# Two conditioned attention layers: inputs laid out by partition, loads from two engines, bias rows spread by products, and a new order of the steps

## The diff under test

Host side, x, the weights and the output are stored by partition, so that each partition's part of a transfer is one run; the two wide weight arrays become three arrays per layer. ScalarE issues five of the loads ahead of its first work, SyncE the others. The bias rows are loaded into partition 0 alone (5 KB); TensorE multiplies a column of ones by them, one row to 128 partitions, into three PSUM banks, and ScalarE copies these to `row_bc`. The steps of all stages and their banks are laid out anew: TensorE does layer 0's projections of all tiles first, `mask1` stands at step 30 on VectorE, and layer 1 begins after the last `out0`.

```diff
@@ START
-        x_t0=(6, 27, 31, 34),
-        k0=(11, 48, 52, 73),
-        qv0=(19, 38, 61, 113),
-        cond=28,
-        qk_t=(45, 81, 98, 138),
-        att0=(56, 94, 107, 145),
-        y0=(69, 105, 122, 155),
-        film0=85,
-        film_t0=101,
-        y_t0=(104, 132, 158, 197),
-        out0=(125, 149, 177, 224),
-        x_t1=(153, 180, 218, 244),
-        k1=(164, 194, 234, 251),
-        q1=(167, 189, 241, 253),
-        film1=171,
-        scores0=(182, 211, 256, 262),
-        film_t1=188,
-        scores1=(199, 206, 259, 265),
-        v1=(202, 221, 245, 278),
-        probs_t=(216, 237, 273, 281),
-        y1=(228, 269, 286, 292),
-        stats1=(248, 284, 300, 312),
-        y_t1=(290, 298, 314, 322),
-        out1=(304, 316, 325, 329),
+        rows=(3,),
+        x_t0=(7, 23, 26, 31),
+        k0=(16, 38, 42, 45),
+        qv0=(17, 39, 46, 47),
+        cond=(32,),
+        qk_t=(82, 85, 98, 102),
+        att0=(93, 97, 110, 119),
+        y0=(105, 107, 130, 137),
+        film0=(118,),
+        film_t0=(129,),
+        y_t0=(126, 135, 156, 164),
+        out0=(162, 165, 180, 183),
+        x_t1=(184, 189, 204, 212),
+        k1=(205, 206, 225, 227),
+        q1=(199, 201, 223, 224),
+        film1=(166,),
+        scores0=(217, 220, 243, 247),
+        film_t1=(190,),
+        scores1=(221, 222, 248, 249),
+        v1=(213, 251, 272, 273),
+        probs_t=(239, 246, 266, 270),
+        y1=(256, 265, 283, 286),
+        stats1=(279, 287, 297, 309),
+        y_t1=(291, 307, 312, 321),
+        out1=(314, 325, 326, 331),
...
-        mask0=3,
-        z_norm=(5, 15, 16, 24),
-        k0_max=(20, 55, 59, 82),
-        q0=(29, 57, 72, 123),
-        v0=(39, 62, 86, 128),
-        mask1=42,
-        att0=(66, 99, 115, 150),
-        x1=(131, 154, 181, 230),
-        k1=(169, 201, 240, 254),
+        z_norm=(5, 20, 24, 27),
+        k0_max=(21, 52, 64, 67),
+        q0=(57, 60, 76, 88),
+        v0=(69, 71, 86, 94),
+        mask1=(30,),
+        att0=(101, 103, 121, 131),
+        x1=(167, 171, 187, 193),
+        k1=(211, 215, 240, 242),
...
-        w = [sb(f"w{n}_sb", [P, HALVES, 4 * D]) for n in range(2)]
+        wk, wqv, wo = ([sb(f"{n}{layer}_sb", [P, HALVES, width]) for layer in range(2)] for n, width in (("wk", D), ("wqv", 2 * D), ("wo", D)))
+        ones_row = y1[0:1, 0, 0, :]
...
-            x_rows = x.rearrange("(t p) d -> p t d", p=P)
-            w_rows = [weights.rearrange("(k p) n -> p k n", p=P) for weights in (w0, w1)]
-            film_rows = [weights.rearrange("(k p) n -> p k n", p=P) for weights in (film_w0, film_w1)]
-
-            def load_weights(layer, at, count, loaded):
-                sp.dma_start(w[layer][:, :, at:at + count], w_rows[layer][:, :, at:at + count]).then_inc(loaded[layer], 16)
-
-            sp.dma_start(x_all[:, 0, :], x_rows[:, 0, :]).then_inc(x_in[0], 16)
+            sp.dma_start(x_all[:, 0, :], x[:, 0, :]).then_inc(x_in[0], 16)
             sp.dma_start(cols[:, :], columns).then_inc(columns_in, 16)
-            sp.dma_start(mask0_i[:, :], mask0.rearrange("s n -> (s n)").unsqueeze(0)).then_inc(mask0_in, 16)
-            load_weights(0, WK, D, wk_in)
-            sp.dma_start(x_all[:, 1:TILES, :], x_rows[:, 1:TILES, :]).then_inc(x_in[1], 16)
-            load_weights(0, WQ, 2 * D, wqv_in)
+            sp.dma_start(x_all[:, 1:TILES, :], x[:, 1:TILES, :]).then_inc(x_in[1], 16)
             sp.dma_start(cond_sb[:, :], cond).then_inc(cond_in, 16)
-            sp.dma_start(row_bc[:, :, :], rows.partition_broadcast(P)).then_inc(rows_in, 16)
-            sp.dma_start(film_w[0][:, :, :], film_rows[0]).then_inc(film_w_in[0], 16)
             sp.dma_start(mask1_add[:, :], mask1.rearrange("s n -> (s n)").partition_broadcast(ONES_K)).then_inc(mask1_in, 16)
             sp.dma_start(mask1_col[:, :], mask1_by_token).then_inc(mask1_col_in, 16)
-            load_weights(0, WO, D, wo_in)
-            load_weights(1, WK, D, wk_in)
-            load_weights(1, WQ, 2 * D, wqv_in)
-            sp.dma_start(film_w[1][:, :, :], film_rows[1]).then_inc(film_w_in[1], 16)
-            load_weights(1, WO, D, wo_in)
-
-
-            out_rows = out.rearrange("(t p) d -> p t d", p=P)
+            sp.dma_start(film_w[0][:, :, :], film_w0).then_inc(film_w_in[0], 16)
+            sp.dma_start(wk[1][:, :, :], wk1).then_inc(wk_in[1], 16)
+            sp.dma_start(wqv[1][:, :, :], wqv1).then_inc(wqv_in[1], 16)
+            sp.dma_start(film_w[1][:, :, :], film_w1).then_inc(film_w_in[1], 16)
+            sp.dma_start(wo[1][:, :, :], wo1).then_inc(wo_in[1], 16)
+
             for t in range(TILES):
                 sp.wait_ge(out_ready, t + 1)
-                sp.dma_start(out_rows[:, t, :], x_all[:, t, :]).then_inc(stored, 16)
+                sp.dma_start(out[:, t, :], x_all[:, t, :]).then_inc(stored, 16)
             sp.wait_ge(stored, 16 * TILES)
...
+                for _ in turn(step, start["rows"]):
+
+                    pe.wait_ge(rows_in, 16)
+                    take("rows", 0, rows_ready, ROW_BANKS)
+                    for n in range(0, len(ROWS), 2):
+                        part = row_bc[0:1, n:min(n + 2, len(ROWS)), :].rearrange("o r d -> o (r d)")
+                        mm = pe.matmul(psum[:, BANK["rows"][0] + n // 2, 0:part.shape[1]], ones_row[:, :], part, start=True, stop=True)
+                    mm.then_inc(rows_ps, 1)
...
+                for _ in turn(step, start["rows"]):
+                    act.wait_ge(rows_ps, 1)
+                    for n in range(0, len(ROWS), 2):
+                        part = row_bc[:, n:min(n + 2, len(ROWS)), :].rearrange("p r d -> p (r d)")
+                        ins = act.copy(part, psum[:, BANK["rows"][0] + n // 2, 0:part.shape[1]])
+                    ins.then_inc(rows_ready, 1)
...
+            dve.memset(ones_bf[:, :], 1.0)
+            dve.memset(ones_row[:, :], 1.0).then_inc(ones_ready, 1)
...
-                        dve.wait_ge(rows_in, 16)
+                        dve.wait_ge(rows_ready, 1)
...
+            act.dma_start(wk[0][:, :, :], wk0).then_inc(wk_in[0], 16)
+            act.dma_start(mask0_i[:, :], mask0.rearrange("s n -> (s n)").unsqueeze(0)).then_inc(mask0_in, 16)
+            act.dma_start(row_bc[0:1, :, :], rows.unsqueeze(0)).then_inc(rows_in, 16)
+            act.dma_start(wqv[0][:, :, :], wqv0).then_inc(wqv_in[0], 16)
+            act.dma_start(wo[0][:, :, :], wo0).then_inc(wo_in[0], 16)
...
+    def by_partition(a):
+        return a.reshape(-1, P, a.shape[-1]).swapaxes(0, 1)
...
-        "x": np.asarray(x).reshape(CORES, SEQS * T, D),
+        "x": np.asarray(x).reshape(CORES, TILES, P, D).swapaxes(1, 2),
...
-        "w0": np.concatenate([g["L0_cond_Wq"], g["L0_cond_Wv"], g["L0_cond_Wk"], g["L0_cond_film_out_W"]], 1),
-        "w1": np.concatenate([g["L1_cond_q_w"], g["L1_cond_v_w"], g["L1_cond_k_w"], by_parity(g["L1_cond_out_w"])], 1),
-        "film_w0": g["L0_cond_film_emb_W"],
-        "film_w1": halves_by_parity(g["L1_cond_emb_w"], 1),
+        "wk0": by_partition(g["L0_cond_Wk"]),
+        "wqv0": by_partition(np.concatenate([g["L0_cond_Wq"], g["L0_cond_Wv"]], 1)),
+        "wo0": by_partition(g["L0_cond_film_out_W"]),
+        "wk1": by_partition(g["L1_cond_k_w"]),
+        "wqv1": by_partition(np.concatenate([g["L1_cond_q_w"], g["L1_cond_v_w"]], 1)),
+        "wo1": by_partition(by_parity(g["L1_cond_out_w"])),
+        "film_w0": by_partition(g["L0_cond_film_emb_W"]),
+        "film_w1": by_partition(halves_by_parity(g["L1_cond_emb_w"], 1)),
```

More of the change, by code:

```diff
@@ L99 @@
[L99 to L108, removed]
+        z_stats=(1, 10, 11, 12),
+        mask0=(2,),
+        z_norm=(5, 20, 24, 27),
+        cond_silu=(18,),
+        k0_max=(21, 52, 64, 67),
@@ new lines @@
+        k0_shift=(25, 56, 66, 70),
+        k0_rec=(53, 65, 77, 80),
+        q0=(57, 60, 76, 88),
+        q0_max=(62, 63, 84, 91),
+        cond=(74,),
+        v0=(69, 71, 86, 94),
+        mask1=(30,),
+        att0=(101, 103, 121, 131),
+        y0_rec=(111, 115, 141, 146),
+        y0=(112, 117, 142, 148),
+        b_stats=(114, 122, 145, 151),
+        b_mv=(116, 124, 147, 152),
+        film0=(136,),
+        silu0=(158, 161, 176, 178),
+        x1=(167, 171, 187, 193),
+        c_stats=(169, 174, 188, 196),
@@ new lines @@
+        c_mv=(170, 177, 192, 202),
+        k1=(211, 215, 240, 242),
+        scores0_max=(226, 229, 250, 255),
+        scores0=(228, 231, 252, 257),
+        film1=(198,),
+        scores1_max=(232, 235, 258, 261),
+        scores1=(234, 238, 260, 264),
+        v1=(219, 263, 282, 284),
+        y1_rec=(268, 275, 290, 294),
+        y1=(269, 276, 292, 296),
+        e_stats=(271, 278, 293, 303),
+        e_mv=(274, 280, 295, 306),
+        e_var=(285, 299, 300, 313),
+        e_norm=(289, 305, 308, 318),
@@ L109 @@
+        silu1=(311, 322, 323, 329),
+        out=(317, 327, 330, 332),
     ),
     "act": dict(
[L111 to L130, removed]
+        rows=(9,),
+        x_t0=(13, 34, 37, 41),
+        cond=(15,),
```

(107 more changed lines are left out.)

49 lines of the change are left out of this document (14 added, 35 removed).

## The program it belongs to

```python
# x [64, 64, 256], cond [64, 512]; H = 16 heads of 16; two layers, one after the other
def layer0(x, emb, src_mask, ...):
    xn = layernorm(x) * norm_scale + norm_bias
    q, k, v = xn @ Wq + bq, xn @ Wk + bk, xn @ Wv + bv
    k = where(src_mask == 1, -inf, k); v = where(src_mask == 1, 0, v)
    q = softmax(q, over the 16 channels of a head)
    k = softmax(k, over the tokens)
    attn = einsum('bhse,bhsd->bhed', k, v)
    y = einsum('bhtd,bhed->bhte', q, attn)
    scale, shift = split(silu(emb) @ film_emb_W + film_emb_b)
    h = (layernorm(y) * g + b) * (1 + scale) + shift
    return x + silu(h) @ film_out_W + film_out_b

def layer1(x, emb, src_mask, ...):
    xn = layer_norm(x, norm_w, norm_b)
    q, k = xn @ q_w + q_b, xn @ k_w + k_b
    att = softmax(q k^T per head + (1 - src_mask) * -1e6, over the keys)
    v = (xn @ v_w + v_b) * src_mask
    y = att v
    scale, shift = split(silu(emb) @ emb_w + emb_b)
    h = layer_norm(y, ...) * (1 + scale) + shift
    return x + silu(h) @ out_w + out_b
```

## Baseline

| | before |
|---|---|
| time, slowest core, median of 3 | 101.15 us |
| profiled execution: its own time | not given apart from its span |
| profiled execution: span of the slowest core | 99.7 us (cores 95.5 to 99.7) |
| mean granted TensorE clock of that core | 0.949 |
| busy TensorE / VectorE / ScalarE / GpSimd | 80.9 / 71.6 / 54.4 / 45.2 us |
| HBM read / written | 5.54 / 0.52 MB |
| DMA packets | 4344, of them 2598 under 2 KB |
| largest loads | film weights 2 x 1024 KB, row_bc 640 KB, q/v weights 2 x 512 KB |

### Profiler output for the unedited kernel

The page is one execution under the profiler, slowest core; times in us unless marked ns, Lnnn a source line. Parts: engine busy times, 40 slices in busy tenths (PEclk is TensorE's granted clock), DMA queues, the critical chain, the costliest instruction groups (busy, mean ns, idle before and its releaser), DMA issues.

```text
span 99.7 us, 1629 instructions; the slowest of 8 cores (95.5 to 99.7 us)
## 1 busy us (share of the span) xinstructions
PE 80.9 (81%) x496; PEld 60.8 (61%) x496; DVE 71.6 (72%) x198; ACT 54.4 (55%) x153; POOL 45.2 (45%) x106
## 2 busy tenths in 40 slices
PE   5857049999606999595899999999999999978860
PEld 5725033667104937352685797899997889947420
DVE  1417015999998646988597599998799996996531
ACT  5030024893029178398789759392965284662720
POOL 5707402799704769449999779004220002013000
PEclk9999999999985589999999999999999999996699
DMA  2698689997000000000000000000000000001012
GB/s 52 155 224 127 175 221 346 311 368 239 6 0 7 7 0 0 3 0 0 0 0 0 7 0 0 0 7 0 0 0 0 0 0 3 7 0 53 23 38 97
DMA packets 4344, 6.17 MB, mean 62 GB/s; under 512 B 550, under 2 KB 2598, under 8 KB 4336
## 3 DMA queue, kind: packets, MB, share of 16 engines
q1 hardware_dynamic: 4336, 6.07, 21.9%
HBM read 5.54 MB, written 0.52 MB: 61 GB/s over the span
## 4 chain that ended last, share of the span: by engine, by line
PE 38%; DVE 34%; DMA 10%; ACT 6%; issue 5%; SPq 2%; POOL 1%; ACTq 0%
DMA cond_sb<-in_cond 10%; PE psum L350 8%; PE psum L358 8%; PE psum L344 5%; PE psum L369 4%; PE psum L491 3%; ACT h L914 3%; DVE scores_max L728 3%; DVE y L745 2%; DVE v_block L721 2%; DVE scores L733 2%; PE psum L446 2%; PE psum L502 2%; PE psum L511 2%; DVE e_stats L751 1%
## 5 line engine op out<-in xcount | busy, mean ns | idle before, releaser
L350 PE MATMUL psum<-w_sb,x_t 128*128 128x512 f32 (+1 forms) x32 | 13.7, 554 | 5.5 <-DMA w_sb<-in_w 4.5
L358 PE MATMUL psum<-x_t,w_sb 128*128 128x128 f32 x96 | 14.8, 308 | 0.0
L914 ACT ACTIVATE h<-psum,film 128x64 f32<-128x64 f32 x32 | 10.3, 404 | 6.4 <-PE psum L344 4.7
L358 PEld LDWEIGHTS psum<-x_t,w_sb 128*128 128x128 f32 x96 | 13.0, 214 | 0.9 <-issue 0.4
L878 POOL TENSOR_TENSOR e_rstd<-e_var,minus_half 128x2 f32<-128x2 f32 x4 | 2.8, 695 | 19.0 <-DVE e_var L765 19.0
L350 PEld LDWEIGHTS psum<-w_sb,x_t 128*128 128x128 f32 x32 | 5.9, 207 | 8.8 <-issue 8.4
L811 POOL TENSOR_TENSOR film_low<-film_w_sb,film_high 128x512 fp32r<-128x512 f32 x8 | 10.7, 1349 | 0.0
L350 PE MATMUL psum<-w_sb,h_silu 128*128 128x256 f32 x32 | 9.6, 427 | 1.2 <-DVE h_silu L560 1.2
L942 ACT ACTIVATE k_e<-psum,k_shift 128x64 f32<-128x64 f32 x16 | 4.8, 323 | 7.9 <-DVE k_shift L641 7.9
L905 ACT ACTIVATE x_t<-psum,cols 128x128 f32<-128x128 f32 x16 | 6.4, 454 | 4.8 <-PE psum L344 4.6
L491 PE MATMUL psum<-k_block,q_par 128*128 128x256 f32 x32 | 8.9, 379 | 0.0
(11 more groups left out here) (132 smaller groups left out, 188.2 us busy)
## 6 DMA issues: line engine op xcount, KB each, us to landing
film_w_sb<-in_film_w SPq DMA_DIRECT2D x2, 1024.0 KB, 12.9
w_sb<-in_w SPq DMA_DIRECT2D x4, 256.0 KB, 11.3
w_sb<-in_w SPq DMA_DIRECT2D x2, 512.0 KB, 11.0
row_bc<-in_rows SPq DMA_DIRECT2D x1, 640.0 KB, 11.2
out<-x_all SPq DMA_DIRECT2D x4, 128.0 KB, 1.7
x_all<-in_x SPq DMA_DIRECT2D x1, 384.0 KB, 4.7
mask_add<-in_mask SPq DMA_DIRECT2D x1, 130.0 KB
x_all<-in_x SPq DMA_DIRECT2D x1, 128.0 KB, 2.2
```

Of the source, the lines that this page charges most:

```text
L350: mm = pe.matmul(dst, x_t[:, k, :], weights[:, k, :], start=(k == 0), stop=(k == HALVES - 1))
L358: mm = pe.matmul(dst[:, half * P:(half + 1) * P], w[layer][:, k, c:c + P], x_t[:, k, :], start=(fresh and k == 0), stop=(k == HALVES - 1), ...
L914: ins = act.activation(h[:, t, half, T * s:T * s + T], part(half, s), ACT.Identity, bias=film[layer][:, 1, half, n:n + 1], scale=film[laye ...
```

## Forecast, written ahead of the run

Taken as bounds: TensorE's wait for layer 0's q/v weights, then for VectorE's attention copy. Gains of 3.5 and 1 us less 0.5 leave 4.0, so 101.15 goes to 97.2 us (93.5 to 101, 8 cases of 10).

## On the chip

Slower: a run takes 4.6% more time than it did.

The changed kernel takes 105.79 us (median of 4 runs, 105.38 to 106.85), the kernel before 101.43 us beside it (100.96 to 101.91): a ratio of 1.046, with a 95% interval of 1.039 to 1.053. It is slower by 4.4 us.

A forecast was written before the change was run, and what follows sets the result against it.

The forecast's parts named there:

- Step 1: At the head, q/v weights land 3 to 4 us earlier, so TensorE's 4.5 us weight wait shrinks by about 3.5.
- Step 2: Row products at the head and the stricter split of the layers together give back about 0.5 us.
- Step 3: VectorE's gap at 10 to 15 us takes the mask split; with earlier weights, first attention copy 3 to 4 us earlier.
- Step 4: Layer 0: 1 us of TensorE's 4.2 us attention-copy wait goes; none of the half clock's 2.5 us is counted.
- the strongest way to the other side: Layer 0 on all tiles first: new TensorE gaps and half clock lose another 5.5 us, ending at 102.7; slower had 0.10.

## Afterwards

### Why the prediction was wrong

**The outcome and its main cause.** 97.2 us were predicted (93.5 to 101) and 105.79 measured, a ratio of 1.046. The main cause is the new order of the steps. (A span is a core's time from its first instruction to its last; the tail is the part of it behind the last y1 product of layer 1.) With the old tables of steps and banks put back and all the rest of the change kept, row products included, the kernel took 102.36 us, a ratio of 1.0056. In the mean of the cores over all runs the new order costs 3.8 us of span (99.2 to 103.0). By the profiles 2.4 us of it are met in the tail: 15.9 us against 13.5. What the traces show there: on the profiled cores, tile 0 is turned at 87.80 us, behind the last y1 product, where the kernel before turned it at 84.96, ahead of it; and VectorE makes tile 0's last step (`silu1`) only after the normalisation of tiles 1 and 2, 2.1 us after its input is there. `out1` of tile 0 starts 5.6 us after the last y1 product instead of 0.8, and `out1` of three tiles is left for TensorE's last 4.5 us, most of them at half clock. That the order costs the time is shown; that it costs it through these steps is read from the traces and not shown by a run. With only layer 1's order put back the tail was 13.5 us again, but that kernel as a whole was slower (108.19 us), because its last y1 came 4.5 us later; a repair was not found.

**Step 1: the weights land 3 to 4 us earlier and 3.5 us of their wait go.** Right in kind, with luck in the size. With the new layout and both issuers, but the old order and no row products, the kernel took 99.47 us against 101.45, and the mean span fell by 3.0 us. But the wait of 4.5 us that I started from is that of the slowest core. On the others TensorE waited 0.8 to 3.5 us for these weights, 2.5 in the mean of all eight, and in that mean the first q/v product started only 1.4 us earlier (10.5 instead of 11.9). VectorE's first attention copy, which I had put 3 to 4 us earlier, came 2.7 us earlier in this kernel (26.5 instead of 29.2). In the changed kernel it came 1.0 us later than before (30.2).

**Step 2: row products and the stricter split of the layers together 0.5 us.** This term of the sum is the step that failed, in both of its parts. The stricter split is the new order, and it costs 3.8 us of mean span, as above. The six instructions of the row products stand ahead of the first turned tile and hold TensorE from 5.25 to 9.85 us, and ScalarE copies the result before it serves tile 0. In the old order, in the mean of the cores, the first tile is turned at 6.6 us without them and at 10.0 with them, and the first q/v product starts at 10.5 and at 14.5: later than in the kernel before, although its weights no longer keep it waiting. There the products cost 3.8 us of mean span (95.4 without, 99.2 with) and ate up all that the loads gave. In the new order they cost about 1.4 us, by the 34 cores whose granted clock was 0.88 or more in its runs: much of that early delay is hidden behind what the order itself costs. I had looked at five short rows and had not costed 1,280 columns of fp32 output. By the Trainium skill, in "FP8 and Floating Point Precision", TensorE Precision Notes, a true FP32 product takes 4 passes, and in "TensorE: Matmul & The Clock Gate", "Wait — 56ns, not 53.3ns?", products that follow each other start columns / 1.2 GHz apart while the array is cold. An estimate from these two pages of the Trainium skill is 1,280 x 4 / 1.2 GHz = 4.27 us; the trace agrees with 4.60 us. The granted clock reads 1.00 there, but four q/v instructions took 3.62 us at 14.25 us and four like them 1.88 us at 20.39 us, so the products at the head ran at about half the later rate.

**Step 3: the mask split fills VectorE's gap.** It did not. Its step number is lower, but in VectorE's list it stands behind the step that needs ScalarE's tanh of the condition, which ScalarE made at 11.87 us, after its copies of the bias rows, and behind tile 0's maximum and shift, which waited for the late first tile. It ran from 16.30 to 21.3 us, and VectorE was busy 1.51 of the 5 us from 10 to 15. With the new order but no row products the split began at 13.8 us in the mean of the cores, with them at 16.3, before the change at 19.2. I took the new place in the list for a new time.

**Step 4: the wait for the attention copy shrinks, the half clock is not counted.** On the profiled core the wait (4.2 us on the slowest core before, 1.0 to 4.4 on all) and the half clock at 29 to 35 us did go, as hoped; on three other cores a stretch of half clock came at 35 to 40 us in its place (granted 0.66 to 0.70). A new gap of 5.4 us came at 40.6 to 46.0 us, 3.3 to 5.4 us on the eight cores, with half clock up to 52.8 us. It ends when ScalarE has normalised tile 2, whose attention output VectorE takes up at 42.76 us, behind its film steps from 39.07 on; all four tiles' projections are done by then, and TensorE has nothing else in its list ahead of that tile. I had named such gaps as the strongest way to the other side, at 102.7 us, and put 0.10 on slower; its 5.5 us are more than the 3.5 that I had counted for the loads, and no row says where they come from. So the direction was named, but not its size nor its place. Of the half clock in the middle little hangs: with the gap filled so that the clock stayed at 1.00, the ratio went from 1.046 to 1.033, and the mean span fell by 1.5 us (103.0 to 101.5) for 8.7 us less at half clock ahead of the last y1 product. I had reckoned 2.5 us for five. What the idle wait itself costs is not shown, since the filler leaves it. Making the film weights' low parts earlier did not bring the film products forward and changed nothing (105.86 us), and starting layer 1 of tile 0 earlier on TensorE and ScalarE, with VectorE's list left as it was, made it 109.70 us.

**What the prediction never looked at** is the end of the kernel. All its rows were from the first 35 us. The tables of steps show it, without a trace. On TensorE tile 0's `y_t1` stood at 290, ahead of the last tile's `y1` at 292, and now stands at 291, behind that `y1` at 286. VectorE's `silu1` of tile 0 stood at 301, ahead of the last tile's `y1` at 303, and now stands at 311, behind that tile's `y1` at 296 and behind `e_norm` of tiles 1 and 2.

**How the parts add up**, each a mean over the cores; the last column is over the recorded runs (without one of the kernel before in which four cores were granted 0.80 to 0.85), the others over the profiled one (for new loads and new order six of its cores):

| kernel | first q/v product | first attention copy | last y1 ends | tail | span, all runs |
|---|---|---|---|---|---|
| before | 11.9 | 29.2 | 84.8 | 13.0 | 98.2 us (26 runs) |
| new loads and layout | 10.5 | 26.5 | 81.7 | 13.0 | 95.4 us (5) |
| the same and row products | 14.5 | 29.9 | 86.1 | 13.5 | 99.2 us (10) |
| new loads and new order | 10.6 | 28.8 | 85.7 | 16.2 | 101.6 us (34 cores) |
| all three (the changed kernel) | 14.2 | 30.2 | 86.9 | 15.9 | 103.0 us (4) |

The loads give about 3 us. The row products cost 3.8 us in the old order and 1.4 in the new; the new order costs 6.2 us without the row products and 3.8 with them. So the two costs overlap, and either way the order is the greater. Most of the longer tail is waiting and not half clock: in the profiles of the kernels with fillers four cores had only 3.5 us of half clock in the tail and still took 15.0 to 15.8 us for it, while the six cores of the kernel before with 2.1 to 3.4 us of half clock took 12.5 to 13.2 (half clock worked out from the mean granted clock between the last y1 product and TensorE's last instruction). That leaves about 2 of the 2.9 us to the waits. What remains open is which change in the order makes the rest of its cost, the part ahead of the tail; and steps and banks were only put back together, so their shares are not known apart.

### What to carry to other kernels

When a change reorders a whole pipeline, cost the end as well as the head: look for the point at which the last big product is done, and count what each tile still has to do behind it. Look there for finished work of one tile that waits in an engine's list behind the unfinished work of others. A small operation put ahead of the first tile can cost nearly its full time (here 3.8 of 4.6 us in the old order, 1.4 in the new): cost it by its output columns and passes, not by its input rows, and try it where the engine waits anyway. Read a wait on all cores before putting it into a sum; here 4.5 us on the slowest were 2.5 in the mean. Test loads and order apart; here a gain of 3.0 us was hidden by the parts that came with it.

### What the runs showed of the hardware

- In this kernel a product over a single input row cost what one over 128 rows did: the six row instructions (four of 512 columns, two of 256) took 4.60 us at the head, 0.92 us for each 512 columns, and the q/v product with 128 rows took 3.62 us for four of 512 columns at 14.25 us, 0.91 us each. Four such instructions took 1.88 us at 20.39 us. The granted clock is given as 1.00 in both stretches, so at the very head of this kernel that row doesn't tell the rate.
- Small VectorE operations stretched while GpSimd worked on the film weights: two operations that write `film` took 2.42 us at 40.21 us, while GpSimd ran three `film_low` operations from 38.87 to 42.60, and the same two for layer 1 took 0.26 us at 56.74 us, with no `film_low` beside them. In the kernel before the two took 1.36 us from 39.82 us, and GpSimd's one `film_low` there ran from 39.81 to 41.07. The times go together in both; no run changed the one alone.
- Filler products of 128 columns ran at 0.06 us each (84 in 4.87 us), about half of what I had read off the 32 warm-up products at the head (3.60 us). The clock stayed at 1.00 where they closed the whole gap; where 2.5 us of it stayed open, it fell to 0.50.
